# A four-layer kernel on one core: the first chunk's attention is loaded one unit sooner, and the ending is reordered with a square root and a Newton step for the last chunk

### What is the reference?

```python
def _layernorm(x, axis=-1, eps=1e-05):
    m = jnp.mean(x, axis=axis, keepdims=True)
    v = jnp.var(x, axis=axis, keepdims=True)
    return (x - m) / jnp.sqrt(v + eps)

# x: (4, 1024, 128) float32
x = _layernorm(x + _L0_attn_ref(x, w_qkv, w_out))    # causal softmax attention, 16 heads of 8, then @ w_out
x = _layernorm(x + _L0_ffn_ref(x, ...))              # gated feed-forward, 512 wide, four products
x = _layernorm(x + _L1_attn_ref(x, Wq, Wk, Wv, Wo))  # linear attention with decay, 16 heads of 64
x = _layernorm(x + _L1_ffn_ref(x, ...))              # 8 experts, each token goes to its top 2:
...
    for e in range(E):
        h = jax.nn.gelu(jnp.einsum('bpd,dm->bpm', x, W_in[e]) + b_in[e], approximate=False)
        y = jnp.einsum('bpm,md->bpd', h, W_out[e]) + b_out[e]
        out = out + combine[..., e, None] * y
```

### What does the change do?

In the last two units, SyncE issues chunk 0's loads of batches 0 to 2 in unit 14, after its own first half is written, and not in unit 15. The product of batch 3's chunk 0 stands at group 8 of the last unit and not at group 9. At the end, the store of chunk 0 is issued ahead of the wait for the scatters, and those of chunks 1 to 6 only once the fetch of the last chunk has landed. GpSimd's powers of chunks 0 and 1 stand two tiles sooner, and that of chunk 2 stands behind the tiles. For chunk 6, the product of mean and scale moves to VectorE. For chunk 7, ScalarE takes the square root of the variance, VectorE its reciprocal and one Newton step for the inverse root, and VectorE normalises. ScalarE takes a square root of part of `ident` before it normalises, whose result is not used.

```diff
         def experts(e, me, tiles):
...
-                if me == "pool" and j >= NTILE - GAP - 3 * NEAR_END + 1 and (NTILE - GAP - 2 - j) % 3 == 0:
-                    scales(NEAR_END - 1 - (NTILE - GAP - 2 - j) // 3)
-
+                if me == "pool" and j in (NTILE - GAP - 7, NTILE - GAP - 4):
+                    scales((j - NTILE + GAP + 7) // 3)
+
+            last = T // P - 1
+
+            def store(c, done, n):
+                e.wait_ge(done, n)
+                e.dma_start(out_v[c], parts[c][1]).then_inc(s_out, 16)
             if me == "sp":
+                store(0, s_norm, 1)
                 landed(NTILE - GAP)
                 for c in range(WHOLE, T // P):
                     fetch(c)
-                for c in range(T // P):
-                    e.wait_ge(s_norm, c + 1)
-                    e.dma_start(out_v[c], parts[c][1]).then_inc(s_out, 16)
+                e.wait_ge(s_parts[last], 32)
+                for c in range(1, last):
+                    store(c, s_norm, c + 1)
+                store(last, s_norm_last, 1)
                 e.wait_ge(s_out, 16 * T // P)
-            if me == "dve":
-                for c in range(NEAR_END, T // P):
-                    for part in range(3):
-                        average(c, part)
             if me == "pool":
-                for c in range(NEAR_END, T // P):
+                for c in range(NEAR_END - 1, last - 1):
                     scales(c)
+                e.wait_ge(s_d, 4 * (last - 1) + 4)
+                nc.gpsimd.tensor_tensor(rstd_e[:, last - 1, :], var_e[:, last - 1, :], minus_half[:, :], ALU.pow)\
+                    .then_inc(s_rstd4, 1)
             if me == "act":
-                for c in range(T // P):
+                nc.scalar.activation(sd_e, ident[:, 0:B], ACT.Sqrt)
+
+                def normalise(c):
                     one, two = parts[c]
-                    e.wait_ge(s_rstd4, 3 * c + 3)
                     for t in range(4):
                         ins = nc.scalar.activation(two[:, t, :], one[:, t, :], ACT.Identity,
                                                    bias=less_e[:, c, t:t + 1], scale=rstd_e[:, c, t:t + 1])
                     ins.then_inc(s_norm, 1)
+                for c in range(last - 1):
+                    e.wait_ge(s_rstd4, 3 * c + 3)
+                    normalise(c)
+                e.wait_ge(s_d, 4 * last + 4)
+                nc.scalar.activation(sd_e, var_e[:, last, :], ACT.Sqrt).then_inc(s_sd, 1)
+                e.wait_ge(s_less, 1)
+                normalise(last - 1)
+            if me == "dve":
+                for c in range(NEAR_END, last):
+                    for part in range(3):
+                        average(c, part)
+                average(last, 0)
+                average(last, 1)
+                e.wait_ge(s_rstd4, 3 * (last - 1) + 1)
+                nc.vector.scalar_tensor_tensor(out=less_e[:, last - 1, :], in0=mv_e[:, last - 1, :, 0], scalar=-1.0,
+                                               in1=rstd_e[:, last - 1, :], op0=ALU.mult, op1=ALU.mult).then_inc(s_less, 1)
+                average(last, 2)
+                one, two = parts[last]
+                guess, rstd = less_e[:, last, :], rstd_e[:, last, :]
+                e.wait_ge(s_sd, 1)
+                nc.vector.reciprocal(guess, sd_e).then_inc(s_root, 1)
+                e.wait_ge(s_root, 1)
+                nc.vector.tensor_tensor(rstd, guess, guess, ALU.mult).then_inc(s_root, 1)
+                e.wait_ge(s_root, 2)
+                nc.vector.tensor_tensor(rstd, rstd, var_e[:, last, :], ALU.mult).then_inc(s_root, 1)
+                e.wait_ge(s_root, 3)
+                nc.vector.tensor_scalar(rstd, rstd, -0.5, 1.5, ALU.mult, ALU.add).then_inc(s_root, 1)
+                e.wait_ge(s_root, 4)
+                nc.vector.tensor_tensor(rstd, rstd, guess, ALU.mult).then_inc(s_root, 1)
+                e.wait_ge(s_root, 5)
+                for t in range(4):
+                    ins = nc.vector.tensor_scalar(two[:, t, :], one[:, t, :], mv_e[:, last, t, 0:1], rstd[:, t:t + 1],
+                                                  ALU.subtract, ALU.mult)
+                ins.then_inc(s_norm_last, 1)
...
         @block.sync
...
                 if not first:
                     weighted(u - 1, 1)
-                if last:
+                weighted(u, 0)
+                if isinstance(u, int) and u == NU - 2:
                     first_in(slice(0, B - 1), s_in0, NU - 1)
-                weighted(u, 0)
                 if last:
                     first_in(slice(B - 1, B), s_in1, NU)
...
         @block.tensor
...
                     if last and g == 4:
                         first_product(range(B - 1))
-                    if last and g == NG - 1:
+                    if last and g == NG - 2:
                         first_product(range(B - 1, B))
```

More of the change, by code:

```diff
@@ L324, in program @@
         var_e, rstd_e, less_e = (reuse([P, T // P, B]) for _ in range(3))
+        sd_e = reuse([P, B])
         reuse = carve(rot_ab, 4096)
@@ L365, in program @@
         s_d = sem("s_d")
-        s_rstd4, s_norm = sem("s_rstd4"), sem("s_norm")
+        s_rstd4, s_norm, s_norm_last = sem("s_rstd4"), sem("s_norm"), sem("s_norm_last")
+        s_sd, s_less, s_root = sem("s_sd"), sem("s_less"), sem("s_root")
         s_out = sem("s_result")
```

### Where does the old version spend its time?

One profiled execution on the slowest core, in us unless ns is written; L12 is line 12 of the kernel. 1 busy time (PEld: TensorE's weight loads), 2 busy tenths in 40 slices (PEclk: granted clock), 3 DMA queues, 4 the chain that ended last, 5 costly groups with the idle time before them and its releaser, 6 DMA issues. The chain is left out here.

```text
span 1332.6 us, 44686 instructions
## 1 busy us (share of the span) xinstructions
PE 1225.6 (92%) x16747; PEld 752.6 (56%) x16747; DVE 930.7 (70%) x1960; ACT 646.4 (49%) x1330; POOL 473.2 (36%) x516
## 2 busy tenths in 40 slices
PE   6799999999999997999999999999999998999993
PEld 3344444444444442355656565665647565789993
DVE  6788888778887872248586866858686783867665
ACT  3366766666677665343242424223242521446655
POOL 7412111121211121006162533616254451657555
PEclk8999999999999998899999999999999999999996
DMA  7462112222111211322130403113040213423344
GB/s 194 138 224 51 48 50 57 55 56 56 50 47 50 64 30 49 107 62 49 30 95 16 108 0 86 38 32 93 16 108 6 68 29 115 110 56 88 84 141 133
DMA packets 84771, 96.33 MB, mean 72 GB/s; under 512 B 15840, under 2 KB 67040, under 8 KB 84496
## 3 DMA queue, kind: packets, MB, share of 16 engines
q1 hardware_dynamic: 79140, 82.17, 22.6%
q0 software_dynamic: 5472, 12.07, 3.0%
q10 hardware_dynamic: 12, 0.01, 0.0%
HBM read 51.33 MB, written 22.56 MB: 55 GB/s over the span
## 5 line engine op out<-in xcount | busy, mean ns | idle before, releaser
L1921 DVE TENSOR_REDUCE arena<-banks 128x4 f32<-128x512 f32 (+3 forms) x336 | 343.3, 1066 | 80.6 <-PE banks L1683 76.3
L1855 ACT ACTIVATE arena<-banks 128x512 f32<-128x512 f32 x576 | 304.8, 605 | 151.1 <-PE banks L1683 145.9
L1683 PE MATMUL banks<-arena 99*32 99x512 bf16 (+7 forms) x6144 | 334.3, 329 | 24.0 <-ACT arena L1855 11.4
L1683 PEld LDWEIGHTS banks<-arena 96*32 96x32 bf16 (+1 forms) x6144 | 150.2, 96 | 187.8 <-ACT arena L1855 66.0
L493 PE MATMUL banks<-arena,h 128*128 128x512 f32 x512 | 226.7, 593 | 2.4 <-DVEq L419 1.0
L2056 POOL TENSOR_SCALAR_AFFINE_SELECT arena<-arena 128x512 f32<-128x512 f32 x128 | 79.6, 634 | 368.0 <-ACT arena L1855 367.1
L1750 PE MATMUL banks<-arena 128*32 128x512 f32 (+3 forms) x1536 | 153.5, 489 | 11.1 <-POOL arena L2056 10.9
L493 PEld LDWEIGHTS banks<-arena,h 128*128 128x128 f32 x512 | 94.7, 190 | 110.0 <-issue 104.7
L658 ACT ACTIVATE arena<-banks,sh 128x512 f32<-128x512 f32 x64 | 44.0, 687 | 218.4 <-PE banks L493 218.4
L697 POOL TENSOR_TENSOR arena<-arena,qdec 128x512 f32<-128x512 f32 x64 | 87.7, 1393 | 68.2 <-DVE arena L601 48.1
L1683 PE MATMUL banks<-mask_qk,identb 128*32 128x128 bf16 x2048 | 102.0, 221 | 0.3 <-issue 0.3
(11 more groups left out here) (210 smaller groups left out, 1787.4 us busy)
## 6 DMA issues: line engine op xcount, KB each, us to landing
arena<-arena SPq DMA_DIRECT2D x160, 128.0 KB, 2.9
arena<-k_parts SPq DMA_DIRECT2D x96, 96.0 KB
arena<-rows SPq DMA_DIRECT2D x71, 65.0 KB, 2.9
arena<-q_parts SPq DMA_DIRECT2D x64, 64.0 KB
arena<-best SPq DMA_DIRECT2D x16, 256.0 KB, 4.3
k_parts<-arena SPq DMA_DIRECT2D x24, 128.0 KB, 3.7
q_parts<-arena POOLq DMA_DIRECT2D x24, 128.0 KB, 3.2
arena<-q_parts SPq DMA_DIRECT2D x32, 96.0 KB
```

Of the source, the lines that this page charges most:

```text
L1683: ins = nc.tensor.matmul(dst[c:c + 32, :], lhs[:, c:c + 32], rhs, start=start, stop=stop, skip_group_check=True)
L1855: nc.scalar.activation(pe_[:, s % NSLOT, :], score[s % NBANK], ACT.Exp, scale=SCALE0)\
L1921: nc.vector.tensor_reduce(mx[:, 1 if k0 else 0, qt, hs[0]:hs[-1] + 1], src, AX.X, ALU.max)\
```

### How fast was the old version?

| | before |
|---|---|
| median of 3 runs | 1337.45 us (1337.13 to 1339.59) |
| the profiled execution, its own time | 1334.37 us |
| its span in the trace | 1332.6 us |
| TensorE matmul busy | 1225.6 us (92%) |
| VectorE busy | 930.7 us (70%) |
| ScalarE busy | 646.4 us (49%) |
| GpSimd busy | 473.2 us (36%) |
| granted TensorE clock, mean | 0.982 |
| last unit of the attention | about 501 to 534 us |
| last matmul to the end of the span | about 1311 to 1332.6 us |

### Faster or slower?

Run time went down by 0.8%.

| | before | after |
|---|---|---|
| median, the 4 runs of each compared | 1337.29 us (1336.25 to 1339.59) | 1325.28 us (1324.29 to 1327.32) |
| ratio, 95% interval | | 0.992 (0.9902 to 0.9938) |
| the profiled execution, its own time | 1334.37 us | 1327.32 us |
| its span | 1332.6 us | 1325.6 us |
| TensorE matmul busy | 1225.6 us | 1225.5 us |

The medians are 12.0 us apart, and the interval of the ratio is 8 to 13 us. The forecast was 7.4 us.

The account below looks back on a forecast made before the run. The prediction took the wait that ends last to bound the attention's last unit, and a chain through DMA, VectorE, GpSimd and ScalarE the end. 4.2 + 2.4 + 0.8 = 7.4 us, from 1337.45 to about 1330.0 us, between 1327.5 and 1333.5.

Parts of the forecast that it names:

- Its sum for the attention: Attention's last unit: 4.2 us from loading batches 0 to 2 sooner plus 2.4 us from batch 3's earlier product.
- Its path to the end of the program: After the last expert tile: a chain through DMA, VectorE, GpSimd and ScalarE sets the end; 0.8 us to gain.
- The sooner loads: Attention's last unit, batches 0 to 2: reciprocal and product inputs ready before unit 15 begins, 4.2 us less.
- the second term: Score matmuls behind TensorE's wait in the last unit: running slow at 1.94 us, counted as 1.2 us to gain.
- The sooner product of batch 3: Last unit: a group earlier the product does not stall, and GpSimd's triangle follows the exponential, 2.4 us less.
- The end: Last chunk's variance to result from 3.3 to about 2.5 us, last fetch sooner; 0.8 us counted in all.
- The held-back stores: Stores 1 to 5 held back: last fetch lands about a microsecond sooner, VectorE gains only 0.6 us.
- the 0.6 us that the prediction gave back: Program's end: six stores queue behind the fetch, the last pair nearly together, so 0.8 us counted, not 1.4.
- the 3 us jam: Slower outcome: held-back stores saturate DMA queues, final store 3 us late, earlier saving swallowed; about 1340 us, slower given 0.03.
- The saving carried through: Stages after the attention: mostly TensorE's own work, so the saving should carry through to the end.

### Why was the prediction wrong in size, and where it was right?

The change made the kernel 12.0 us faster (1337.29 to 1325.28 us), where 7.4 us were forecast. The main cause is the attention's last unit. With its two edits alone (loads of batches 0 to 2 a unit sooner, product of batch 3 a group sooner) the kernel took 1327.76 us beside 1336.93, 9.1 us less (6.4 to 11.8). In its trace the stretch from shortly before the last unit (5 us ahead of its first exponentials) to the next layer's products was 40.13 us, as in the changed kernel (40.11), against 50.47 before.

Two steps of the prediction failed. Its sum for the attention stopped at the end of the unit, and left out the matmuls behind it, which had run at half clock (0.50 granted) and gave back 2.9 us. Its path to the end of the program ran through the last chunk's result and store, where GpSimd's drain set the end. In the two traces the attention's 10.4 us stand against 6.6 forecast, and the end's 3.0 against 0.8.

**The sooner loads: right in mechanism, a little small.** The prediction took 3.0 us for TensorE's wait for VectorE and 1.2 us for the slow score matmuls behind it. The rows that it named for the second term give only 0.7 us (1.94 against 0.83 + 0.40), so that term was mis-sized from the start. With this edit alone the kernel took 1331.47 us beside 1337.19, and its stretch was 5.3 us shorter. Between the traces of the kernel before and the changed one, the stretch up to group 8's scores is 5.1 us shorter: 3.0 us are the wait and 2.0 us are matmuls that had run slow. The prediction looked at the score matmuls alone, but the values' eight took 1.92 us too, not 1.03, and the product's six 1.62, not 0.94.

**The sooner product of batch 3: right inside the unit, and the largest single miss behind it.** The forecast 2.4 us from GpSimd's last triangle is what the traces show (9.74 us from group 8's scores to the first projection became 7.36). The step that failed is that the sum stopped at the end of the unit. TensorE had waited 2.43 us and then 0.98 us at that place, and the next layer's projections began at a granted clock of 0.50, that is 1.2 GHz: 1.9 to 2.0 us a pair instead of 1.02, and 11.40 us to the next products instead of 8.48. That is 2.9 us, more than the wait itself. The granted clock from 535 to 540 us was 0.50 before and 1.00 after. With the product moved alone, the earlier 2.72 us wait still in place and the matmuls behind that one still slow, the projections ran at 1.0 us a pair and the kernel took 1330.57 us beside 1337.19. With the loads moved alone they began at 1.9 to 2.0 us as before. So the idle stretch just ahead of them is the cause. The Trainium skill, TensorE: Matmul & The Clock Gate, section "What's actually happening", says that the throttled state is the default and that activity releases it. This trace agrees: the granted clock was 0.50 behind the gap and back at 1.00 from about 541 us, while matmuls ran.

**The end: 0.8 us forecast, 3.0 us in the traces, 4.1 us (1.5 to 6.9) by the ratio with the end's edits alone** (1333.37 us beside 1336.93). The last chunk's path from variance to result was sized right (2.40 us against 3.28). What failed is the assumption that this result and its store set the end. They did not: the last store had landed at 1330.3 us, and the program ended at 1332.6, because GpSimd's drain ended 6.1 us after GpSimd's last instruction. Taking the last chunk off GpSimd removed that limit. With only the last chunk's inverse root and normalisation changed in the kernel before, the drain ended at 1333.8 us, ahead of the store's landing at 1334.0, and from the last variance to the end it was 5.5 us; by the times (1335.5 us beside 1336.93, ratio 0.9967 to 1.0008) that run shows no clear gain. From the last variance to the end there were 7.87 us in the kernel before and 5.70 in the changed one, which is 2.2 us less. The store's landing came only 0.3 us of these nearer to the variance (5.6 to 5.3 us), since 0.6 of the path's 0.9 us went to a slower store; the other 1.9 us are the wait for the drain. In the changed kernel drain and store end together, at 1325.3 and 1325.2 us. It was shown the other way too. With one GpSimd multiplication of 0.20 us added to the changed kernel behind the last result, the last store had landed by 1322.6 us and the program ended at 1326.4, 3.8 us later, where the changed kernel has 0.3.

**The order of the powers: left out of the sum.** A power of GpSimd stood between the last two scatters, and now stands behind them. From the start of the last run of matmuls to the last scatter it took 4.12 us before and 3.42 after. In four traces of other kernels with the old order it was 4.14 to 5.16 us, and in two with the new order 3.37 and 3.39. The difference is 0.7 to 1.8 us; that the power's place is the cause is read from its row between the two scatters, as no run moved the powers alone. In the pair of traces these 0.7 us, the 2.2 behind the last variance and 0.2 between scatter and variance make up the end's 3.0.

**The held-back stores: little gained, less than forecast.** The prediction expected the last fetch about 1 us sooner and 0.6 us of it to reach VectorE. Counted from the last scatter, the fetch had landed by 8.3 us, against 8.8 before, but chunk 6's averages began at 6.5 us and not at 6.0. They kept VectorE busy, as the prediction had foreseen (the last of them started at 1317.55 us, chunk 7's first at 1317.63), and the last variance came 10.89 us after the last scatter, against 11.06: 0.2 us in this pair of traces. In the two other traces with the stores held back it came after 10.40 and 10.46 us, in the four others without after 10.65 to 11.21. The last store landed 2.9 us after the last result, against 2.3 before, which is the 0.6 us that the prediction gave back; the 3 us jam that it feared as the slower outcome did not come. No run held the stores back alone.

**The saving carried through.** The prediction expected the later stages to be mostly TensorE's own work. From the next layer's products to the last run of matmuls it was 763.20 us before and 764.94 after. The six other traces have 764.83 to 766.38 us, the two with the old attention 764.83 and 766.38, so the 763.20 is a low one, and nothing shows that the saving was given back.

**The start scatters.** The profile of the changed kernel was 4.7 us late at the first point of the stretch (500.54 and not 495.88 us), and 4.6 us of this were there by 104 us, far ahead of the edits; from 30 to 40 us its granted clock was 0.68, and 1.00 before. Over all eight traces the first point came between 495.21 and 500.54 us, later in the three that had the end's full edits (498.40, 498.37 and 500.54) than in the five without them (495.21 to 497.71). Whether this is chance was not tried.

### What carries over to other kernels?

When a wait of TensorE goes away, look past the wait at the durations of the same matmuls behind it, also in the next stage: here a wait cut from 2.4 to 0.5 us gave 2.9 us more in matmuls that no longer ran at 1.2 GHz. The end of a program is not its last store alone: compare the landing of the last store with the rows of the block's end, and if an engine's drain ends later, take that engine's last instructions away first. On an engine that works in program order, look for a small instruction that stands ahead of the last transfer and is needed only later: here a power of about 1 us stood between the last two scatters, though what it cost was not measured alone.

### What did the runs show of the hardware that was not expected?

GpSimd's drain at the end of the block took 6.3 us in every trace in which it began with the engine's last instruction of 0.20 us (6297 to 6305 ns), and ended 6.1 us after GpSimd's last instruction in all the others too (7507 ns from 1317.8 in the changed kernel, whose power ended at 1319.21). SyncE's drain in the same place took 7 ns. The Trainium skill, VectorE: DVE Perf Modes, section "The DRAIN you can't avoid", tells of constant drains of about 12 ns on all five engines, from the sequences ahead of and behind the kernel. The drains here are recorded under a line of the kernel itself, so they need not be those; SyncE's is of that size, GpSimd's is not, and for it the measurement decides: 6.3 us.

The chain of waits did not show this. In the kernel before it ended at ScalarE's last normalisation, at 1328.01 us of 1332.6, and named nothing for the 4.6 us behind it.
